# Four edits in a pre-LN layer of linear attention and mixture of experts: batched prefix state update, two-piece weight loads, a moved weight conversion, paired output projection

### What is the reference?

```python
# one layer; x is [2, 4096, 2048], 16 heads of 128, 8 experts, top 2
x = x + attn(layernorm(x))
x = x + moe(layernorm(x))

def attn(x):
    qkv = x @ Wqkv + bqkv                    # [.., 6144]
    q, k, v = heads(qkv)
    o = lightning_attn(q, k, v, slopes)      # S <- decay*S + (k*decay)^T v, causal, decay by head
    return o @ Wout + bout

def moe(x):
    logits = x @ w_gate                      # [.., 8]
    weights, experts = softmax(top2(logits))
    return sum_of_2(weights * (silu(x @ wi_0[e]) * (x @ wi_1[e])) @ wo[e])
```

### Which lines change?

There are four edits. The conversion of Wout moves from behind that of Wqkv, at the start, to behind the q/k/v projection and ahead of the scan, into buffers of its own.
The 16 loads of 256 KB that fill `s_wcg` become two loads of 2 MB, and the matmuls of a column group wait for both before the first chunk.
The state update takes one exponential for 4 tiles of a head, scales the 4 tiles of k into four buffers, and sums the 4 products in PSUM before one addition to S0.
The output projection takes two token tiles per pass over Wout, into banks 0 to 3 and 4 to 7; residual, LayerNorm, transposes and gate then follow for the one tile and the other.

```diff
# start of the program: the loop over Wout's 16 tiles is removed
-    for i in range(NCH):
...
-        t.inc(sync.dma_start(out=s_wqcf[:, par * 3 * C:par * 3 * C + C],
-                             in_=d_wout[i * P:(i + 1) * P, :]), dQp[par], 16)
...
# weights of a column group (prefix k/v; the same for q/k/v)
-            for i in range(NCH):
-                par = i % 2
...
-                t.inc(sync.dma_start(out=s_wcg[:, i * KB:(i + 1) * KB],
-                                     in_=d_wqkvb[i * P:(i + 1) * P, colbase:colbase + KB]), dWp[par], 16)
-                wcg_ld[i] = (par, t.count[dWp[par]])
+            for hf in range(2):
+                if (g, cg) != (0, 0):
+                    t.wait(sync, pe, wcg_user.get(0, 0))
...
+                src = d_wqkvb[hf * KB:(hf + 1) * KB, colbase:colbase + KB].rearrange(
+                    "(c p) n -> p c n", p=P)
+                dst = s_wcg[:, hf * 8 * KB:(hf + 1) * 8 * KB].rearrange("p (c n) -> p c n", n=KB)
+                t.inc(sync.dma_start(out=dst, in_=src), dWp[hf], 16)
+                wcg_ld[hf] = t.count[dWp[hf]]
...
+            t.wait(ten, dWp[0], wcg_ld[0])
+            t.wait(ten, dWp[1], wcg_ld[1])
             for i in range(NCH):
-                t.wait(ten, dWp[wcg_ld[i][0]], wcg_ld[i][1])
                 for pt4 in range(4):
...
# state update
-        for pt4 in range(4):
-            pt = g * 4 + pt4
-            for h in range(H):
-                par2 = (pt4 * H + h) % 2
...
-                t.inc(scal.activation(s_rs[:, 0:1], s_ptsc[:, pt:pt + 1], AF.Exp,
-                                      scale=s_negs[:, h:h + 1]), av)
...
+        for h in range(H):
+            par2 = h % 2
+            t.wait(scal, av, t.count[av])
+            t.inc(scal.activation(s_rs[:, 0:4], s_ptsc[:, g * 4:(g + 1) * 4], AF.Exp,
+                                  scale=s_negs[:, h:h + 1]), av)
+            t.wait(scal, av, t.count[av])
+            if pfx_u_mm.get(par2):
+                t.wait(scal, pe, pfx_u_mm[par2])
+            for pt4 in range(4):
+                dstsl = (s_kbd, s_qbd, s_qT, s_qdT)[pt4][:, par2 * P:(par2 + 1) * P]
+                t.inc(scal.activation(dstsl,
                                       s_kvst[:, pt4 * 4096 + h * P: pt4 * 4096 + (h + 1) * P],
-                                      AF.Identity, scale=s_rs[:, 0:1]), av)
+                                      AF.Identity, scale=s_rs[:, pt4:pt4 + 1]), av)
...
+            for pt4 in range(4):
+                srcsl = (s_kbd, s_qbd, s_qT, s_qdT)[pt4][:, par2 * P:(par2 + 1) * P]
+                mm = ten.matmul(pbank(4 + par2, P), srcsl,
                                 s_kvst[:, pt4 * 4096 + 2048 + h * P: pt4 * 4096 + 2048 + (h + 1) * P],
-                                start=True, stop=True)
+                                start=(pt4 == 0), stop=(pt4 == 3))
...
# behind q/k/v: Wout's conversion
+    for i in range(NCH):
+        par = i % 2
+        if i >= 2:
+            t.wait(sync, dv, wo_cvt[i - 2])
+        else:
+            t.wait(sync, pe, qkv_mm_done[(5, 1)])
+        t.inc(sync.dma_start(out=s_cvf2[:, par * C:(par + 1) * C],
+                             in_=d_wout[i * P:(i + 1) * P, :]), dQp[par], 16)
+        t.wait(vec, dQp[par], t.count[dQp[par]])
...
+        t.inc(vec.tensor_copy(s_cvb2[:, par * C:(par + 1) * C],
+                              s_cvf2[:, par * C:(par + 1) * C]), dv)
+        wo_cvt[i] = t.count[dv]
+        t.wait(sync, dv, wo_cvt[i])
+        t.inc(sync.dma_start(out=d_woutb[i * P:(i + 1) * P, :],
+                             in_=s_cvb2[:, par * C:(par + 1) * C]), dVw[par], 16)
...
# output projection
-    for tt in range(NT):
+    for tpi in range(4):
+        ttA, ttB = 2 * tpi, 2 * tpi + 1
...
         for i in range(NCH):
...
             for b in range(4):
-                mm = ten.matmul(pbank(b, 512), lhs,
+                ten.matmul(pbank(b, 512), lhsA,
+                           s_wostr[:, wpar * C + b * 512: wpar * C + (b + 1) * 512],
+                           start=(i == 0), stop=False)
+            for b in range(4):
+                mm = ten.matmul(pbank(4 + b, 512), lhsB,
                                 s_wostr[:, wpar * C + b * 512: wpar * C + (b + 1) * 512],
                                 start=(i == 0), stop=False)
```

More of the change, by code:

```diff
@@ L165, in build_program @@
     s_inter = at("s_inter", [P, NHC * KB], BF16, 157 * KiB)
+    s_cvf2 = at("s_cvf2", [P, 2 * C], F32, 29 * KiB)
+    s_cvb2 = at("s_cvb2", [P, 2 * C], BF16, 45 * KiB)
     s_xstr = at("s_xstr", [P, 2 * C], F32, 189 * KiB)
@@ L275, in build_program @@
         wq_st[i] = t.count[dQs[par]]
-    for i in range(NCH):
-        par = i % 2
-        t.wait(sync, dv, wq_cvt.get(("o", i - 2), wq_cvt[NCH - 2 + (i % 2)]))
-        t.inc(sync.dma_start(out=s_wqcf[:, par * 3 * C:par * 3 * C + C],
-                             in_=d_wout[i * P:(i + 1) * P, :]), dQp[par], 16)
[L281 to L294, removed]
     e_wq_pe_gate = t.count[dv]
@@ L399, in build_program @@
             brow_ld = t.count[dR]
-            for i in range(NCH):
[L401 to L404, removed]
+            for hf in range(2):
+                if (g, cg) != (0, 0):
+                    t.wait(sync, pe, wcg_user.get(0, 0))
+                elif hf == 0:
                     t.wait(sync, dQs[0], wq_st[NCH - 2])
                     t.wait(sync, dQs[1], wq_st[NCH - 1])
-                t.wait(sync, dWp[par], t.count[dWp[par]])
-                t.inc(sync.dma_start(out=s_wcg[:, i * KB:(i + 1) * KB],
-                                     in_=d_wqkvb[i * P:(i + 1) * P, colbase:colbase + KB]), dWp[par], 16)
-                wcg_ld[i] = (par, t.count[dWp[par]])
+                src = d_wqkvb[hf * KB:(hf + 1) * KB, colbase:colbase + KB].rearrange(
[3 more added lines that the diff above has]
+                wcg_ld[hf] = t.count[dWp[hf]]
             t.wait(ten, av, t.count[av])
@@ L432, in build_program @@
             brow_pe_gate = e_prev_kv_mm
-            for i in range(NCH):
-                wcg_user[i] = e_prev_kv_mm
+            wcg_user[0] = e_prev_kv_mm
             t.wait(scal, pe, e_prev_kv_mm)
@@ L443, in build_program @@
         t.wait(ten, av, kv_evac_ev)
-        for pt4 in range(4):
-            pt = g * 4 + pt4
-            for h in range(H):
-                par2 = (pt4 * H + h) % 2
-                t.wait(scal, av, t.count[av])
-                t.inc(scal.activation(s_rs[:, 0:1], s_ptsc[:, pt:pt + 1], AF.Exp,
-                                      scale=s_negs[:, h:h + 1]), av)
[L451 to L454, removed]
-                                      s_kvst[:, pt4 * 4096 + h * P: pt4 * 4096 + (h + 1) * P],
-                                      AF.Identity, scale=s_rs[:, 0:1]), av)
[L457 to L461, removed]
-                                s_kvst[:, pt4 * 4096 + 2048 + h * P: pt4 * 4096 + 2048 + (h + 1) * P],
-                                start=True, stop=True)
[L464 to L469, removed]
@@ new lines, in build_program @@
+        for h in range(H):
[9 more added lines that the diff above has]
+                t.inc(scal.activation(dstsl,
+                                      s_kvst[:, pt4 * 4096 + h * P: pt4 * 4096 + (h + 1) * P],
+                                      AF.Identity, scale=s_rs[:, pt4:pt4 + 1]), av)
+            e_ksc = t.count[av]
+            t.wait(ten, av, e_ksc)
+            if par2 in ub_dv:
+                t.wait(ten, dv, ub_dv[par2])
+            for pt4 in range(4):
+                srcsl = (s_kbd, s_qbd, s_qT, s_qdT)[pt4][:, par2 * P:(par2 + 1) * P]
+                mm = ten.matmul(pbank(4 + par2, P), srcsl,
+                                s_kvst[:, pt4 * 4096 + 2048 + h * P: pt4 * 4096 + 2048 + (h + 1) * P],
+                                start=(pt4 == 0), stop=(pt4 == 3))
+            pfx_u_mm[par2] = t.inc(mm, pe)
+            t.wait(vec, pe, pfx_u_mm[par2])
+            t.wait(vec, dv, t.count[dv])
+            t.inc(vec.tensor_tensor(s_S0[:, h * P:(h + 1) * P], s_S0[:, h * P:(h + 1) * P],
+                                    pbank(4 + par2, P), ALU.add), dv)
+            ub_dv[par2] = t.count[dv]
@@ L508, in build_program @@
         brow_ld = t.count[dR]
[L509 to L515, removed]
+        for hf in range(2):
+            t.wait(sync, pe, wcg_user[0])
+            src = d_wqkvb[hf * KB:(hf + 1) * KB, cg * KB:(cg + 1) * KB].rearrange(
+                "(c p) n -> p c n", p=P)
+            dst = s_wcg[:, hf * 8 * KB:(hf + 1) * 8 * KB].rearrange("p (c n) -> p c n", n=KB)
+            t.inc(sync.dma_start(out=dst, in_=src), dWp[hf], 16)
+            wcg_ld[hf] = t.count[dWp[hf]]
         for grp in range(2):
@@ L543, in build_program @@
                 brow_pe_gate = qkv_mm_done[(cg, grp)]
-                for i in range(NCH):
-                    wcg_user[i] = qkv_mm_done[(cg, grp)]
+                wcg_user[0] = qkv_mm_done[(cg, grp)]
             t.wait(scal, pe, qkv_mm_done[(cg, grp)])
@@ L564, in build_program @@
```

(184 more changed lines are left out.)

### What does the profiler show before the change?

The page is one execution under the profiler, slowest core; times in us unless marked ns, Lnnn a source line. Parts: engine busy times, 40 slices in busy tenths (PEclk is TensorE's granted clock), DMA queues, the critical chain, the costliest instruction groups (busy, mean ns, idle before and its releaser), DMA issues.

```text
span 6621.2 us, 44490 instructions; the slowest of 8 cores (6578.8 to 6621.2 us)
## 1 busy us (share of the span) xinstructions
PE 3200.0 (48%) x13620; PEld 1347.5 (20%) x13620; DVE 972.1 (15%) x1865; ACT 993.8 (15%) x2786; POOL 0.2 (0%) x4
## 2 busy tenths in 40 slices
PE   0000224234233243153255885444557888888887
PEld 0000111111011021021122332211113333333333
DVE  1111111111101101102110002321000111111111
ACT  1000104004004004004042113431111000000000
POOL 0000000000000000000000000000000000000000
PEclk9999766566565575575666895555558999999999
DMA  5665542542542542642521220014444111112111
GB/s 192 257 214 195 183 157 84 185 153 87 189 140 93 203 135 80 212 137 81 173 73 54 67 61 7 1 51 146 149 149 146 64 58 61 60 64 70 64 58 77
DMA packets 197537, 766.59 MB, mean 116 GB/s; under 512 B 20888, under 2 KB 21145, under 8 KB 158396
## 3 DMA queue, kind: packets, MB, share of 16 engines
q1 hardware_dynamic: 123584, 394.61, 18.1%
q10 hardware_dynamic: 73728, 369.13, 16.0%
HBM read 612.65 MB, written 151.01 MB: 115 GB/s over the span
## 4 chain that ended last, share of the span: by engine, by line
PE 43%; DMA 26%; DVE 11%; ACT 9%; issue 8%; ACTq 1%; DVEq 1%; SPq 0%
DMA s_cvf<-wffn_im 18%; PE pb L421 4%; PE pb L423 4%; PE pb L921 4%; DVE s_cvb L315 4%; PE pb L923 3%; DMA s_wqcf<-wqkv 3%; PE pb L877 3%; PE pb L880 3%; PE pb L878 3%; PE pb L879 3%; DMA s_wostr<-woutb 3%; PE pb L531 3%; PE pb L533 3%; PE pb L353 2%
## 5 line engine op out<-in xcount | busy, mean ns | idle before, releaser
L421 PE MATMUL pb<-s_wcg,s_lnT 128*128 128x512 bf16 x1536 | 613.0, 399 | 1181.8 <-ACT s_kvst L441 1177.0
L353 PE MATMUL pb<-s_ident,s_lntile 128*128 128x128 bf16 x512 | 135.7, 265 | 1092.2 <-ACT s_lntile L343 850.3
L423 PE MATMUL pb<-s_wcg,s_lnT 128*128 128x512 bf16 x1536 | 611.0, 398 | 0.0
L921 PE MATMUL pb<-s_wo,s_inter 128*128 128x512 bf16 x1024 | 395.0, 386 | 237.5 <-DVE s_out L936 208.2
L421 PEld LDWEIGHTS pb<-s_wcg,s_lnT 128*128 128x128 bf16 x1536 | 156.5, 102 | 1389.8 <-issue 1226.7
L315 DVE CAST s_cvb<-s_cvf 128x2048 bf16<-128x2048 f32 x192 | 235.6, 1227 | 1386.0 <-DMA s_cvf<-wffn_im 1386.0
L877 PE MATMUL pb<-s_lnT,s_wi 128*128 128x512 bf16 x1024 | 388.5, 379 | 28.9 <-DMA s_wi<-wall 16.9
L923 PE MATMUL pb<-s_wo,s_inter 128*128 128x512 bf16 x1024 | 394.4, 385 | 0.0
L879 PE MATMUL pb<-s_lnT,s_wi 128*128 128x512 bf16 x1024 | 388.6, 379 | 0.0
L878 PE MATMUL pb<-s_lnT,s_wi 128*128 128x512 bf16 x1024 | 388.6, 379 | 0.0
L880 PE MATMUL pb<-s_lnT,s_wi 128*128 128x512 bf16 x1024 | 388.5, 379 | 0.0
(11 more groups left out here) (116 smaller groups left out, 2829.6 us busy)
## 6 DMA issues: line engine op xcount, KB each, us to landing
s_cvf<-wffn_im ACTq DMA_DIRECT2D x192, 1024.0 KB, 5.8
s_wcg<-wqkvb SPq DMA_DIRECT2D x480, 256.0 KB, 2.8
wall<-s_cvb ACTq DMA_DIRECT2D x192, 512.0 KB, 2.9
s_wostr<-woutb SPq DMA_DIRECT2D x128, 512.0 KB, 3.5
s_wi<-wall ACTq DMA_DIRECT2D x128, 512.0 KB, 4.3
s_wqcf<-wqkv SPq DMA_DIRECT2D x16, 3072.0 KB, 14.7
s_wo<-wall SPq DMA_DIRECT2D x16, 2048.0 KB, 8.0
wqkvb<-s_wqcb SPq DMA_DIRECT2D x16, 1536.0 KB, 6.1
```

The lines of the kernel that those rows point to most:

```text
L353: t.inc(ten.transpose(pbankb(bk, P), s_lntile[:, par * C + ch * P: par * C + (ch + 1) * P], s_ident[:]), pe)
L421: ten.matmul(pbank(2 * pt4, 512), lhs, s_wcg[:, i * KB:i * KB + 512], start=st_, stop=False)
L423: ten.matmul(pbank(2 * pt4 + 1, 512), lhs, s_wcg[:, i * KB + 512:(i + 1) * KB], start=st_, stop=False)
L921: ten.matmul(pbank(ybanks[0], 512), lhs, wosl[:, hc * KB: hc * KB + 512], start=st_, stop=sp)
```

### How long did it take before?

| what | value |
|---|---|
| time, median of 2 runs | 6619.03 us (6618.21 to 6619.86) |
| the profiled execution's own time | 6622.31 us |
| its span on the slowest core (8 cores: 6578.8 to 6621.2) | 6621.2 us |
| TensorE busy, matmuls | 3200.0 us (48%) |
| VectorE busy | 972.1 us (15%) |
| ScalarE busy | 993.8 us (15%) |
| chain that ended last | TensorE 43%, DMA 26%, VectorE 11%, ScalarE 9%, issue 8% |
| costliest link of that chain | loads of the expert weights for conversion, 18% |

### What was expected?

The prediction took the state update as bound by ScalarE and the output projection as waiting for DMA, with weight loads losing their overlap. Its terms, -180 - 120 + 190 = -110 us, gave 6505 us, range 6390 to 6600.

### What happened to the run time?

New time over old: 0.9729, so faster.

The changed kernel takes 0.9729 of the time before (95% interval 0.9712 to 0.9747), which is about 6440 us against 6619 us (0.9729 x 6619.0), 2.7% less. On the mean of cores 4 to 7 the span fell from 6595.0 to 6413.8 us, by 181 us.

A forecast was written before the change was run, and what follows sets the result against it.

The forecast's parts named there:

- State update, forecast 180 us: State update, bound by ScalarE: 361 us of exponential and scaling pairs become 182 us, saving about 180 us, all on the path.
- 1.9 us a head: State update on ScalarE: one exponential, four scalings and gaps per head, estimated 1.9 us, 96 times, 182 us.
- Output projection, forecast a net 120 us: Output projection, waiting for DMA: 358 us for 128 chunks becomes 237 us for 64; net gain given as about 120 us.
- The step that failed: Output projection: with eight matmuls per chunk, a chunk takes an estimated 3.7 us instead of 2.8, times 64, 237 us.
- that case and its 180 us for the matmuls: Output projection: a higher TensorE clock would give some 180 us instead of 237; no chance of its own stated.
- the gate chain of a pair's first tile: Output projection: the second tile of a pair waits for the first one's gate chain, an estimated 5 us four times.
- Weight loads, forecast a loss of 190 us: Column groups of prefix and q/k/v: 4 MB must land before matmuls begin, 11 us at 17 column groups, 190 us lost.
- the load was taken at 16 us: Weight loads: 4 MB at 8.0 us for 2 MB take some 16 us, about 4.5 hidden behind the eviction.
- Wout's conversion, forecast zero: Wout's conversion, 131 us, moves from the start to ahead of the scan and overlaps nothing there: zero change.
- the two large loads run together at a higher rate: Weight loads: if so, the total gain passes 2%; over 2% faster was given 0.42.
- Its price for ending slower: Whole kernel: 6680 us if the 4 MB take over 25 us and the output projection stays at its pace; slower given 0.05.

### Why was the prediction right in direction and short in size?

Main cause of the measured outcome: the batched state update and the paired output projection gave back 150 to 160 us each, and the new form of the weight loads took some 140 us of that away. Each was shown on the chip by a run of its own. The state update alone, put into the kernel before, took 156 us off a core's span on the mean of the eight (133 to 190). The paired output projection alone shortened the stretch from the scan to the experts from 580.1 to 421.3 us. With the 16 small loads put back into the changed kernel, the span of a core fell by 139 us on the mean of cores 4 to 7 (105 to 158; on the core of the tables from 6419.9 to 6262.1), so without this edit the change would have been the better one. The forecast was 6505 us, a gain of 110; the kernel takes about 6440, a gain of 180, inside the stated range of 6390 to 6600. Over 2% faster was given 0.42 and within 2% 0.53, so the likelier band was the wrong one.

- **State update, forecast 180 us.** Right in its mechanism, and on the path as said. The forecast went by 1.9 us a head and the trace shows 1.81; per prefix group the stretch from first to last exponential fell from about 59 to 27 us, 192 us in six groups. By itself the edit took 156 us off a span on the mean, so not quite all of it came through. Three of four exponentials with their waits are gone, and the four scalings of a head overlap, starting 0.30 us apart at a duration of 0.40. The Trainium skill, "ScalarE: Activation LUTs", section "What ACT_TABLE_LOAD costs", says that ACTIVATEs in sequence overlap by about 93 ns; the trace agrees, with 0.09 to 0.10 us. Before, each scaling waited for the exponential in front of it, and there was nothing to overlap.

- **Output projection, forecast a net 120 us, measured 157 to 159.** This is a mis-sized term, and it holds a slip: 358 us before, less 237 for the matmuls after and 20 for the gate chains, is 101, not 120. The step that failed took TensorE at the low clock, so that eight matmuls to a load would stretch a chunk from 2.8 to 3.7 us. The granted clock in the matmuls of a pair is 0.95 where it was 0.54 in the first tiles before, so eight matmuls at the 2.4 GHz level take about as long as four did at the 1.2 GHz level, and a pass over Wout takes 44 to 46 us for two tiles as it did for one. The forecast named that case and its 180 us for the matmuls, and did not take it; with it the same sum, 358 - 180 - 20, is 158, which was measured. The other part of the term was right: the gate chain of a pair's first tile now stands ahead of the second tile (in the first pair TensorE is idle for 14.34 us before the second tile's transposes and for 9.18 before the first one's, 5.2 us more, where 5 were forecast). With the pairs kept but every chunk loaded twice, the matmuls of a pair took 85.6 us at a clock of 0.56 and the stretch from the scan to the experts 595.7 us, more than the 580.1 before the change. So the number of loads, with the clock that eight matmuls to a load bring, is the cause, and the banks and the joint tail are not. How the gain divides between fewer loads and the clock was not tried; in the first chunk of a pair, still at a granted clock of 0.50, eight matmuls took 3.37 us, where a chunk of the whole pass takes about 2.8, so some 40 us would be the clock's (64 x 0.6, an estimate). The Trainium skill, "TensorE: Matmul & The Clock Gate", section "HAM oscillation — how this bites in real kernels", describes loops that wait for DMA between small batches of matmuls and fall back to the low clock, and advises to arrange the loop for longer runs of matmuls between waits; the trace agrees in the direction, 0.54 with four matmuls to a load and 0.95 with eight.

- **Weight loads, forecast a loss of 190 us, measured 139 on the mean of four cores and 158 on the one read here.** The mechanism was right: TensorE, which used to begin behind the first 256 KB, stands until 4 MB have landed, 14.25 us in the column group shown. The size was off mainly because the load was taken at 16 us, twice the 8.0 us of another 2 MB load; the two halves together land in 13.8 us (1836.9 to 1850.7), 2.2 us less in each of 17 column groups. That it is the wait and not the size of the transfers was shown by leaving the two loads and moving the wait for the second behind the first eight chunks: the waits for these weights fell by 86.2 us, from 233.5 to 147.3, where 87 were expected, and the kernel's time by 55. The Trainium skill, "DMA: Bandwidth & Descriptors", section "Rules for kernel authors", has two rules that meet here: coalesce small transfers into large ones, and issue a DMA early and wait for it late. The trace agrees with the second: the time is lost because the wait was put first. It agrees with the first as far as it goes: the large loads land in 13.8 us, where the 16 issues alone took 21 to 23 us before. But the kernel before issues a small load only when the one two before it has landed, so how much of that is the size and how much the order of issue is not shown; small loads issued without that wait were not tried.

- **Wout's conversion, forecast zero.** Right within 3 us, by the traces of the two kernels alone: -114.4 us at the start, +111.6 us ahead of the scan. No run moved it by itself.

The sum missed by 70 us. Against its terms, the output projection gave 38 us more and the loads cost 51 us less, while the state update gave 24 us less; that is 65, by means over cores. So an error of the other sign hid part of the two. The forecast had said that the gain passes 2% if the two large loads run together at a higher rate; they did, in part, and the high clock in the output projection came on top. Its price for ending slower, 6680 us if the 4 MB take 25 us and the output projection stays at its pace, does not come out of its own terms, which give about 6785 (17 times 20.5 us lost, since 4.5 of the 25 hide behind the eviction, and 180 gained); the case did not arise.

### What carries over to other kernels?

A transfer that feeds a long chain of matmuls is worth as much as its first piece is early: if it is made large for the rate, wait for it piece by piece. Waiting for the second half late gave back part of the loss here, and 16 pieces gave back all of it; a small first piece ahead of large ones was not tried. Where a loop is paced by loads, giving each load more work is nearly free as long as the work fits into the time of the load; it may even bring the higher TensorE clock that makes it fit. A change of several parts is best read stage by stage, and its price on more than one core: here some 320 us of gain (the mean span without the large loads is 6273 us, where it was 6595) and 140 us of loss stood behind 2.7%, and for both the state update and the loads the core of the tables showed the largest difference of all.

### What was not expected of the hardware?

- Doubling TensorE's matmuls to a load left the time of a pass unchanged, and the granted clock went from 0.54 to 0.95 with it; putting the loads back to four matmuls each took it down to 0.56 again. Waits for loads of 0.77 and 0.78 us between the batches of eight did not bring it down:

```profile
4404.32 1.02 PE L720 MATMUL pb<-s_wostr,s_aT 128*128 128x512 bf16 x4 [0.77 <-DMA s_wostr<-woutb]
4405.18 1.03 PE L724 MATMUL pb<-s_wostr,s_aT 128*128 128x512 bf16 x4
4406.99 1.02 PE L720 MATMUL pb<-s_wostr,s_aT 128*128 128x512 bf16 x4 [0.78 <-DMA s_wostr<-woutb]
```

- The rate of the two large loads. From before their issue to the landing of the second, 14.5 us in all, DMA moved 334 GB/s on the mean on this core (a part of it loads of x for the next group); around the 16 small loads of the kernel before, of which its own waits let no more than two be in flight, it moved 142 GB/s over 29.8 us. The two answers on DMA, the changed kernel (1836.5 to 1851 us) and the kernel before (1930.2 to 1960 us):

```profile
DMA packets 2161, 4.84 MB, mean 334 GB/s; under 512 B 33, under 2 KB 33, under 8 KB 2082
```

```profile
DMA packets 2308, 4.22 MB, mean 142 GB/s; under 512 B 257, under 2 KB 257, under 8 KB 2306
```
